# An LSTM step reordered: gate banks regrouped, the choice on VectorE, every matmul in 32-column tiles

### Which function is being tuned?

```python
def step(carry, x_t):
    h, c = carry
    logits = concatenate([h, c, x_t]) @ W_sel.T + b_sel          # 4 modules
    onehot = one_hot(argmax(logits), 4)
    g_all = einsum('bi,sgi->bsg', x_t, W_ih) + einsum('bh,sgh->bsg', h, W_hh) + b_ih + b_hh
    i, f, g, o = split(einsum('bsg,bs->bg', g_all, onehot), 4)   # 128 wide each
    c2 = sigmoid(f) * c + sigmoid(i) * tanh(g)
    h2 = sigmoid(o) * tanh(c2)
    return (h2, c2), h2
```

### What does the change do?

The gate columns are reordered to forget, input, candidate, output, logits. The banks become `g_fi` (forget and input, 128 columns), `g_g` (candidate, 64), `g_o` (64), and one bank `lo` for the logits of the current four steps (4 columns), without a second buffer. The choice is a `tensor_reduce` with max on VectorE instead of a Relu with accumulation on ScalarE. `turn` is four matmuls of 32 columns instead of two of 64, and `bias_part` four of 32 instead of one of 128. The x parts are split into `prepare_early`, ahead of the turns, and `prepare_late`, behind `cr`. The scaling of the biases uses the new slices in the same way as that of the weights; the host's order of the columns follows.

```diff
--- before.py
+++ after.py
@@ -33,8 +33,7 @@
 KROWS = len(PAIRS) * HD
 
 HF = C // 2
-IG, LOGITS, LF = slice(0, 2 * HF), slice(2 * HF, 2 * HF + S), slice(2 * HF, 3 * HF + S)
-F, O, FO = slice(2 * HF + S, 3 * HF + S), slice(3 * HF + S, 4 * HF + S), slice(2 * HF + S, 4 * HF + S)
+FI, G, O, LOGITS = slice(0, 2 * HF), slice(2 * HF, 3 * HF), slice(3 * HF, 4 * HF), slice(4 * HF, 4 * HF + S)
 GATES = 4 * HF + S
 
 LEAD = 2.0 ** 64
@@ -120,7 +119,7 @@
 
                 dve.wait_ge(s_w, 16 * LOADS)
                 w, which = ((wx, 2), (wh, 0))[part]
-                for cols in (slice(0, HF), FO):
+                for cols in (FI, O):
                     nc.vector.tensor_scalar(w[:, s, half, cols], w[:, s, half, cols], 0.5, None, ALU.mult).then_inc(s_sc, 1)
                 nc.vector.tensor_scalar(w[:, s, half, LOGITS], w_sel[:, which, :], w_sel[:, which, s:s + 1], LEAD,
                                         ALU.subtract, ALU.mult).then_inc(s_sc, 1)
...
@@ -802,16 +801,16 @@
             place = sb("place", [BROWS, C], bf16, on=p)
             ob = [sb(f"ob{i}", [C, SPAN, B], on=p) for i in range(2)]
 
-            tig, tf, to = sb("tig", [C, 2 * HF], on=p), sb("tf", [C, HF], on=p), sb("to", [C, HF], on=p)
+            tfi, tg, to = sb("tfi", [C, 2 * HF], on=p), sb("tg", [C, HF], on=p), sb("to", [C, HF], on=p)
             tc = sb("tc", [C, B], on=p)
             uu, vv, c2 = sb("uu", [C, HF], on=p), sb("vv", [C, HF], on=p), sb("c2", [C, HF], on=p)
-            over, behind = sb("over", [C, S], on=p), sb("behind", [C, 1], on=p)
-
-            g_ig, g_lf, g_o = ([ps(f"{n}{i}", on=p) for i in range(2)] for n in ("g_ig", "g_lf", "g_o"))
-            cr, fill = ps("cr", on=p), ps("fill", on=p)
-            s_pl = sem("place_ready")
-            s_ig, s_m, s_f, s_o = sem("ig_ready"), sem("modules_behind"), sem("logits_f_ready"), sem("o_ready")
-            s_tig, s_tf, s_to, s_cc = sem("ig_tanh"), sem("f_tanh"), sem("o_tanh"), sem("c_copied")
+            behind = sb("behind", [C, 1], on=p)
+
+            g_fi, g_g, g_o = ([ps(f"{n}{i}", on=p) for i in range(2)] for n in ("g_fi", "g_g", "g_o"))
+            cr, lo = ps("cr", on=p), ps("logits", on=p)
+            s_pl, s_lo = sem("place_ready"), sem("logits_ready")
+            s_fi, s_m, s_g, s_o = sem("fi_ready"), sem("modules_behind"), sem("g_ready"), sem("o_ready")
+            s_tfi, s_tg, s_to, s_cc = sem("fi_tanh"), sem("g_tanh"), sem("o_tanh"), sem("c_copied")
             s_sel = sem("sel_ready")
             s_u, s_v, s_c2, s_h = sem("u_ready"), sem("v_ready"), sem("c2_ready"), sem("h_ready")
             s_crep, s_hc = sem("crep_ready"), sem("chosen_c_ready")
@@ -820,15 +819,15 @@
             s_ob, s_out = sem("out_ready"), [sem(f"out_stored{i}") for i in range(2)]
             block = p.enter_context(nc.Block())
 
-            ENTRY_FILL, FILL = 16, 0
+            ENTRY_FILL = 16
 
             def steps(k):
                 return min(SPAN, T - k * SPAN)
 
 
             def chosen_c(t):
-                at = HF + S + B * (t % GROUP)
-                return g_lf[t // GROUP % 2][:, at:at + B]
+                at = 2 * HF + B * (t % GROUP)
+                return g_fi[t // GROUP % 2][:, at:at + B]
 
             def chosen_o(t):
                 return g_o[t // GROUP % 2][:, HF + B * (t % GROUP):HF + B * (t % GROUP + 1)]
@@ -858,12 +857,13 @@
             def _(pe):
                 def keep_clock(n):
 
-                    nc.tensor.matmul(fill[:, 0:n], busy[:, 0:C], busy[:, 0:n], start=True, stop=True)
+                    nc.tensor.matmul(lo[:, 0:n], busy[:, 0:C], busy[:, 0:n], start=True, stop=True)
 
 
                 def bias_part(bank, cols):
-                    nc.tensor.matmul(bank[:, 0:cols.stop - cols.start], place[:, :], bp[:, cols],
-                                     start=True, stop=False, skip_group_check=True)
+                    for s in range(S):
+                        nc.tensor.matmul(bank[32 * s:32 * s + WIN, 0:cols.stop - cols.start], place[:, 32 * s:32 * s + WIN], bp[:, cols],
+                                         start=True, stop=False, skip_group_check=True)
 
 
                 def x_part(bank, cols, k, half):
@@ -873,21 +873,26 @@
                                          start=False, stop=False, skip_group_check=True)
 
 
-                def prepare(k, stage):
-                    ig, lf, o = g_ig[k % 2], g_lf[k % 2], g_o[k % 2]
+                def prepare_early(k, stage):
+                    if stage in (1, 2):
+                        x_part(g_fi[k % 2], FI, k, stage - 1)
+                    if stage == 3:
+                        x_part(g_o[k % 2], O, k, 0)
+                        x_part(g_o[k % 2], O, k, 1)
+
+
+                def prepare_late(k, stage):
+                    fi, g, o = g_fi[k % 2], g_g[k % 2], g_o[k % 2]
                     if stage == 0:
-                        bias_part(ig, IG)
-                        bias_part(lf, LF)
+                        bias_part(fi, FI)
+                        bias_part(g, G)
                         bias_part(o, O)
-                        x_part(ig, IG, k, 0)
-                    if stage == 1:
-                        x_part(ig, IG, k, 1)
-                        x_part(lf, LF, k, 0)
-                    if stage == 2:
-                        x_part(lf, LF, k, 1)
-                        x_part(o, O, k, 0)
+                    if stage in (1, 2):
+                        x_part(g, G, k, stage - 1)
                     if stage == 3:
-                        x_part(o, O, k, 1)
+                        bias_part(lo, LOGITS)
+                        x_part(lo, LOGITS, k, 0)
+                        x_part(lo, LOGITS, k, 1)
 
 
                 def state_part(bank, t, cols):
@@ -902,13 +907,14 @@
                 def c_logits(t):
                     at, m = WIN * (t // GROUP), ROW * (t % GROUP + 1)
                     for s in range(S):
-                        nc.tensor.matmul(g_lf[t // GROUP % 2][32 * s:32 * s + m, 0:S], cs[:, at:at + m], wc[:, s, :],
+                        nc.tensor.matmul(lo[32 * s:32 * s + m, 0:S], cs[:, at:at + m], wc[:, s, :],
                                          start=False, stop=False, skip_group_check=True)
 
 
                 def turn(bank, stat, which):
-                    for half in range(2):
-                        last = nc.tensor.matmul(bank[HF * half:HF * (half + 1), :], stat[:, :], which[:, half:ROW:2],
+                    for q in range(4):
+                        half, at = q // 2, 32 * (q % 2)
+                        last = nc.tensor.matmul(bank[32 * q:32 * (q + 1), :], stat[:, at:at + 32], which[:, half:ROW:2],
                                                 start=False, stop=True, skip_group_check=True)
                     return last
 
@@ -921,25 +927,25 @@
                 for _ in range(ENTRY_FILL):
                     keep_clock(512)
                 for stage in range(GROUP):
-                    prepare(0, stage)
+                    prepare_early(0, stage)
+                    prepare_late(0, stage)
                 for t in range(T):
                     k, tt = divmod(t, GROUP)
-                    ig, lf, o = g_ig[k % 2], g_lf[k % 2], g_o[k % 2]
+                    fi, g, o = g_fi[k % 2], g_g[k % 2], g_o[k % 2]
                     if t:
 
                         pe.wait_ge(s_cc, t)
                         c_logits(t)
 
                         pe.wait_ge(s_h, t)
-                        state_part(lf, t, LF).then_inc(s_f, 1)
-                        state_part(ig, t, IG).then_inc(s_ig, 1)
+                        state_part(fi, t, FI).then_inc(s_fi, 1)
+                        state_part(g, t, G).then_inc(s_g, 1)
+                        state_part(lo, t, LOGITS).then_inc(s_lo, 1)
                         state_part(o, t, O).then_inc(s_o, 1)
                     else:
-                        nc.tensor.matmul(cr[:, 0:HF], hs[:, 0:C], hs[:, 0:HF], start=True, stop=True).then_inc(s_ig, 1)
+                        nc.tensor.matmul(cr[:, 0:HF], hs[:, 0:C], hs[:, 0:HF], start=True, stop=True).then_inc(s_fi, 1)
                     if k + 1 < GROUPS:
-                        prepare(k + 1, tt)
-                    if FILL:
-                        keep_clock(FILL)
+                        prepare_early(k + 1, tt)
 
                     nxt = (tt + 1) % GROUP
                     which = sel[tt][:, ROW * nxt:ROW * (nxt + 1)] if t else const(K_SEL0)[:, ROW:2 * ROW]
@@ -962,21 +968,22 @@
                         for s in range(S):
                             last = nc.tensor.matmul(cr[32 * s:32 * s + ROW * (nxt + 1), 0:HF], spread, (c2 if t else uu)[:, :], start=True, stop=True)
                         last.then_inc(s_crep, 1)
+                    if k + 1 < GROUPS:
+                        prepare_late(k + 1, tt)
 
             @block.scalar
             def _(act):
                 nc.scalar.preload_act_table(ACT.Tanh)
                 for t in range(T):
                     k = t // GROUP
```

(36 more changed lines are left out.)

### Where does the old version spend its time?

The page is one execution under the profiler, slowest core; times in us unless marked ns, Lnnn a source line. Parts: engine busy times, 40 slices in busy tenths (PEclk is TensorE's granted clock), DMA queues, the critical chain, the costliest instruction groups (busy, mean ns, idle before and its releaser), DMA issues.

```text
span 1658.8 us, 100650 instructions; the slowest of 8 cores (1617.3 to 1658.8 us)
## 1 busy us (share of the span) xinstructions
PE 1500.9 (90%) x46164; PEld 1151.0 (69%) x46164; DVE 635.4 (38%) x2783; ACT 690.0 (42%) x3750; POOL 66.7 (4%) x172
## 2 busy tenths in 40 slices
PE   8963999989999999999999999999899999999998
PEld 3341666667777777777777777777777777777777
DVE  1253457523333333333333333333333333333333
ACT  2242447734444444444444444444344444444444
POOL 2031111100000000000000000000000000000000
PEclk9965559979999999999999999999999999999999
DMA  9106133000000000000000000000000000000000
GB/s 229 42 29 169 25 51 51 2 2 5 6 5 6 5 6 5 6 5 6 5 6 5 6 5 6 5 6 5 6 5 6 5 6 5 6 5 6 5 6 6
DMA packets 15779, 31.90 MB, mean 19 GB/s; under 512 B 2444, under 2 KB 10780, under 8 KB 15100
## 3 DMA queue, kind: packets, MB, share of 16 engines
q1 hardware_dynamic: 15356, 25.46, 7.1%
HBM read 19.36 MB, written 6.09 MB: 15 GB/s over the span
## 4 chain that ended last, share of the span: by engine, by line
issue 73%; PE 5%; POOL 1%; DVE 0%; ACT 0%; POOLq 0%; DVEq 0%
PE g_ig L898 1%; PE g_lf L911 1%; PE g_lf L898 1%; POOL ob L854 1%; PE g_o L898 0%; PE cr L963 0%; PE g_lf L905 0%; PE fill L861 0%; PE g_ig L872 0%; PE g_o L911 0%; PE g_lf L872 0%; PE g_o L872 0%; PE g_ig L865 0%; PE cr L920 0%; ACT tig L979 0%
## 5 line engine op out<-in xcount | busy, mean ns | idle before, releaser
L898 PE MATMUL g_ig<-wh,hs 128*16 128x128 f32 (+3 forms) x7920 | 332.7, 274 | 17.7 <-issue 17.0
L1002 DVE TENSOR_SCALAR sel<-kc,behind 128x8 f32<-128x8 f32 x495 | 114.6, 231 | 451.4 <-ACT over L975 451.4
L898 PE MATMUL g_o<-wh,hs 128*16 128x64 f32 (+3 forms) x7920 | 230.7, 220 | 25.1 <-issue 24.6
L975 ACT ACTIVATE over<-g_lf 128x4 f32<-128x4 f32 x495 | 85.8, 173 | 370.9 <-PE g_lf L898 370.9
L898 PE MATMUL g_lf<-wh,hs 128*16 128x68 f32 (+3 forms) x7920 | 228.2, 227 | 8.2 <-issue 7.4
L898 PEld LDWEIGHTS g_ig<-wh,hs 128*16 128x16 f32 (+3 forms) x7920 | 206.6, 100 | 32.6 <-issue 32.2
L898 PEld LDWEIGHTS g_o<-wh,hs 128*16 128x16 f32 (+3 forms) x7920 | 186.0, 100 | 35.1 <-issue 34.8
L986 ACT ACTIVATE tc<-g_lf 128x4 f32<-128x4 f32 x496 | 86.4, 174 | 293.8 <-PE g_lf L911 293.6
L1020 DVE SCALAR_TENSOR_TENSOR hs<-g_o,tc 128x4 f32<-128x4 f32 x496 | 80.6, 163 | 267.6 <-ACT tc L986 258.1
L979 ACT ACTIVATE tig<-g_ig 128x128 f32<-128x128 f32 x496 | 138.1, 278 | 73.4 <-PE g_ig L898 39.6
L963 PE MATMUL cr<-c,sel 128*24 128x64 f32 (+3 forms) x3952 | 158.5, 226 | 5.2 <-issue 5.2
(11 more groups left out here) (138 smaller groups left out, 2082.9 us busy)
## 6 DMA issues: line engine op xcount, KB each, us to landing
X<-x_dram SPq DMA_DIRECT2D x31, 250.0 KB, 10.7
q_stack<-q_scratch SPq DMA_DIRECT2D x24, 124.0 KB
k_stack<-k_scratch SPq DMA_DIRECT2D x24, 124.0 KB
v_scratch<-vt SPq DMA_DIRECT2D x4, 496.0 KB
vx<-v_scratch SPq DMA_DIRECT2D x4, 496.0 KB
q_scratch<-parts SPq DMA_DIRECT2D x4, 372.0 KB
k_scratch<-parts SPq DMA_DIRECT2D x4, 372.0 KB
wx<-w_ih_dram SPq DMA_DIRECT2D x1, 1040.0 KB
```

The source lines that it names most:

```text
L898: last = nc.tensor.matmul(bank[32 * s:32 * s + m, 0:n], hs[:, at:at + m], wh[:, s, half, cols], start=False, stop=True, skip_group_check=True)
L975: nc.scalar.activation(over[:, :], lf[:, 0:S], ACT.Relu, accum_out=behind[:, :]).then_inc(s_m, 1)
L1002: nc.vector.tensor_scalar(sel[tt][:, ROW * nxt:ROW * (nxt + 1)], const(K_PICK)[:, ROW * tt:ROW * (tt + 1)], behind[:, 0:1], 0.5, ALU.is_gt ...
```

### How fast was the old version?

| | before |
|---|---|
| time, median of 3 runs | 1666.76 us (1666.75 to 1669.55) |
| profiled execution, its own time | 1660.61 us |
| span of the slowest core in it | 1658.8 us |
| spans of the 8 cores | 1617.3 to 1658.8 us |
| PE busy / weight loads busy | 1500.9 us / 1151.0 us, 46,164 of each |
| DVE busy / ACT busy | 635.4 us / 690.0 us |
| recorded instructions, all engines | 100,650 |
| instruction queue (q8) | 363 packets, 5.95 MB |
| LSTM | from about 353 us to the end |

### Faster or slower?

The edit cost 31.9% of the run time.

| | before | after |
|---|---|---|
| median of 4 runs | 1666.98 us (1666.75 to 1669.55) | 2195.24 us (2194.1 to 2210.16) |
| ratio, 95% interval | 1 | 1.319 (1.314 to 1.324) |
| PE instructions, of matmuls and of loads each | 46,164 | 63,628 |
| recorded instructions, all engines | 100,650 | 135,084 |
| PE / weight loads busy | 1500.9 us / 1151.0 us | 1621.9 us / 1268.7 us |

The step means are those of the profiled executions: distances between neighbouring writes of `hs` in the timeline of VectorE.

The account below looks back on a forecast made before the run. Delivery of instructions to TensorE was taken as the limit: 124 pairs at 29.7 ns, 3.69 us per step, 1828 us, plus 353 us ahead, about 2180, lowered to 2140 us for other waits; range 1720 to 2200.

Parts of the forecast that it names:

- the rival: In each LSTM step, each packet costs a fixed pause: 0.34 becomes 0.48 us per step, end about 1727 us.
- the pauses called issue: TensorE pauses of 0.92 and 0.52 us waiting for no engine, 0.34 us per LSTM step, read as lacking instructions.
- the sum: If delivery limits the LSTM: 124 pairs at 29.7 ns, 3.69 us per step, 1828 us; with 353 us ahead about 2180.
- the supply is a rate: Instruction delivery to TensorE limits the LSTM: one 16 KB packet per 3.75 us, no fixed cost per packet.
- The count: TensorE matmuls per LSTM step, each with its load, go from 88.75 to 124, a factor of 1.40.
- The chain of dependent work: Dependent operations of one LSTM step, hardly moved by the change: 2.2 to 2.5 us, under what delivery allows.
- turns in the tile size of their neighbours: Turns within the LSTM step's chain, with tiles sized like those around them, may save some 0.1 us.
- The discount: Taken off the whole kernel's 2180 us to give 2140, as the measured pace contains waits of other kinds.
- The supply rule: Where delivery limits the LSTM, step time is the number of matmul and load pairs at 29.7 ns each.

Follow-up runs that it names:

- the burst: The kernel before with 4000 tiny bf16 matmuls that wait for nothing put ahead of the LSTM's first step; 1793.55 us in its one run.

### Why was the prediction right, and where it missed?

The main cause of the measured outcome is the number of TensorE instructions. The kernel took 2195.24 us instead of 1666.98 because its step has 124 pairs of matmul and weight load instead of 88.75, and instructions reach TensorE in packets of 256, one per 3.65 us when it is out of them (in the burst). The kernel before, with nothing changed but 36 tiny matmuls per step that nobody reads, took 2175.91 us, 1.320 times its own baseline of 1648.8 us on that chip; the change took the kernel to 1.319 times its time.

The forecast was 2140 us with a range of 1720 to 2200. The time fell 5 us inside the range. Its width took in the rival too, a fixed pause for each packet at 1727 us, so that the range alone says little for the mechanism; the runs do.

- **That the pauses called issue are TensorE waiting for instructions: right.** It had been read from the shape of the pauses alone. A stream of 4000 tiny independent matmuls, put ahead of the LSTM, ran in blocks of exactly 128 pairs in 1.10 us, with pauses of 2.1 to 2.9 us between. In the changed kernel 430 of 436 pauses over 0.5 us end 1.2 to 1.7 us after an instruction packet has landed. A packet is 16 KB and holds 256 instructions: from before to after, 136 packets more came for 34,928 more matmuls and loads, 257 for each. The prediction had reckoned some 277 in a packet, from the instructions of all engines; the queue's packets match those of TensorE alone (92,328 before and 127,256 after are 361 and 497 packets of 256, and the queue moved 363 and 499), and the sum did not use the number. In the burst 256 instructions were started in 1.10 us, and the next ones came 3.65 us after the first.

- **That the supply is a rate and not a fixed cost per packet: right, and it decided the size.** It was read from pauses that stayed away for some 9 us after one slower stretch (granted clock 0.50 from 1107.8 to 1111.2 us), which is thin. The changed kernel with its turns and bias put back to the wide tiles of the kernel before, 109 pairs per step, took 1990.74 us, where the rate gave 1960 and a fixed pause 2110. The four kernels with at least 88.75 pairs all take 29.3 to 30.1 ns per pair.

- **The count, 88.75 to 124 pairs: right.** Recorded matmuls rose by 17,464, which is 35.2 for each of the 496 steps, against 35.25 counted in the code.

- **The chain of dependent work at 2.2 to 2.5 us: right in range, of no weight.** The shortest tenth of the steps of the kernel before took up to 2.29 us. With the new order and wide turns it was 2.46 to 2.49 us, so the new order seems to lengthen the chain by some 0.2 us, where turns in the tile size of their neighbours were to save 0.1 (the three turns took 0.39 us instead of 0.50, in the median from the first load of `vv` to that of `cr`); no kernel with the new order was free of the limit of supply, so this number is a reading and not a test. TensorE's waits for other engines did grow, from 0.13 to 0.34 us per step, nearly all for the choice `sel`. The kernel before with the 36 tiny matmuls reached the same factor, 1.320 against 1.319, with the old chain, so the longer one cost next to nothing on top of the supply.

- **The discount was the mistake.** The sum, 124 pairs at 29.7 ns (3.68 us, written as 3.69) for 496 steps, with the 353 us ahead of the LSTM, came to 2180 us, and 40 us were then taken off because the measured pace contained waits of other kinds. It does contain some, since supply alone took 28.5 ns per pair in the burst. But there was nothing to take off: packets go on arriving during other waits (in the changed kernel 48 landed in the 160 us of stretches over 0.3 us that another engine ended, one per 3.3 us), and the surplus of about 1 ns did not shrink as the count rose. The changed kernel took 29.8 ns per pair, against the 29.7 of the sum, and ended 15 us above it and 55 us above the forecast. What the 1 ns is, these runs don't separate.

- **The supply rule is too sharp where need and supply are nearly equal.** The same rule gave 1490 to 1510 us for the kernel before with the input's product (the x parts) left out, which took 1569.17. It has 76.75 pairs per step, and there an average isn't enough: packets came 3.45 to 4.0 us apart in the burst, and 0.11 us of pauses per step remained of 0.34. Stretches at a granted clock of 0.50 added some more.

- **The granted clock, which the prediction did not speak of, fell, and cost little.** It was 1.00 in the LSTM before and 0.85 after, and the pace per pair was nearly the same, 29.6 and 29.8 ns. Within the changed kernel, steps that start in 10 us windows at the full granted clock took 3.58 us (153 steps), the others 3.76 us (333). Long pauses both lengthen a step and stand beside a lower clock, so this puts the clock's part at no more than about 0.12 us per step, some 55 of the 528 us, an estimate from above. In the burst, where matmuls were busy for 36.61 of 109.10 us, the granted clock was 0.51.

### What carries over to other kernels?

When idle time of TensorE has no releaser and falls in the middle of a run of ready matmuls, count instructions before looking at order or tile shapes: here 256 of them (128 matmuls with their loads) took 3.65 us to arrive where all were tiny, in the burst, and some 3.8 us in the LSTM before and after. In an unrolled kernel like this one, splitting a matmul into four for the sake of tile sizes, or giving a few columns a bank and a pass of their own, is paid in that currency even where the engine has idle time: the wide turns and bias, 15 pairs fewer per step, took 204 us off. Where the rest of the step takes longer than the supply, as nearly in the kernel without x parts (76.75 pairs in 2.47 us), fewer instructions gain less: 12 pairs fewer took 0.16 us off a step, 13 ns for each. The test is cheap: add tiny matmuls that nobody reads, and see if the time follows their number.

### What did the runs show of the hardware that was not expected?

- TensorE held a stock of about two packets. In the burst, after several us of slow filler matmuls, 249 pairs ran through before the first pause. Counting landed packets against started instructions in that trace up to the first pause, slow stretches ahead of the LSTM included, puts the largest stock at some 520 instructions (an estimate).
- A tiny pair of 4 columns starts every 8.6 ns (128 in 1.10 us) at the granted clock of 0.5, so engine time is less than a third of the 28.5 ns that the supply takes for it.
- The supply is one 16 KB packet per 3.65 us, though the packets keep the DMA engines only slightly busy (1.7% of 16 engines in the changed kernel for eight of them in 30 us). It is not their load that limits it. On the slowest core of each of the six kernels no two of these packets were under way at once, and in the burst a round is made of three delays: 1.1 us from the start of a block to the next packet's start, 1.1 us for the packet, 1.4 us from its landing to the first instruction out of it. Why each takes as long, these runs don't show.
